# Where the expert activations are computed, and which PSUM banks hold the turned probabilities

**Trace summary.** How to read it: one execution, slowest core, us unless ns; L and a number is a source line. 1 busy time by engine, 2 the same in 40 slices (tenths; PEclk the granted TensorE clock), 3 DMA queues, 4 the chain that set the end, 5 groups by cost and what they waited for, 6 DMA issues and landing times. The chain is left out here.

```text
span 1993.8 us, 39276 instructions
## 1 busy us (share of the span) xinstructions
PE 1650.8 (83%) x11095; PEld 1133.2 (57%) x11095; DVE 1307.9 (66%) x3117; ACT 1076.3 (54%) x2031; POOL 580.2 (29%) x468
## 2 busy tenths in 40 slices
PE   4769979896777769999898999899769977888749
PEld 3647745564656645775676577577645633333448
DVE  4543367626999976665664666466568788888525
ACT  4123336435555546765674776577427654777403
POOL 2000011105888862432231332223111040000034
PEclk9869979988898889999999999999969977999859
DMA  1400000000000000000000000000040000000021
GB/s 46 178 1 1 0 1 1 1 1 1 1 1 1 1 1 1 2 1 2 2 0 3 1 1 1 2 2 0 2 145 1 1 1 0 1 1 1 1 76 50
DMA packets 14018, 26.50 MB, mean 13 GB/s; under 512 B 2115, under 2 KB 10504, under 8 KB 13087
## 3 DMA queue, kind: packets, MB, share of 16 engines
q1 hardware_dynamic: 12351, 21.34, 3.0%
q0 software_dynamic: 1504, 3.16, 0.5%
HBM read 18.31 MB, written 6.64 MB: 13 GB/s over the span
## 5 line engine op out<-in xcount | busy, mean ns | idle before, releaser
L1996 DVE COPY l2x_probsT<-ps 128x384 f32<-128x384 f32 x256 | 142.6, 557 | 190.4 <-PE ps L1820 188.4
L1925 ACT ACTIVATE product_keys<-ps,l2x_neg_max 128x589 f32<-128x589 f32 x256 | 192.8, 753 | 109.4 <-DVE l2x_neg_max L1990 55.8
L1416 POOL TENSOR_TENSOR l1f_sums<-l1f_sim 128x2048 f32<-128x2048 f32 x64 | 231.1, 3643 | 67.1 <-DVE l1f_sim L1498 38.0
L1435 PE MATMUL ps<-ident,l1f_chosen 128*128 128x128 f32 x1024 | 148.0, 294 | 68.2 <-DVE l1f_chosen L1533 47.3
L1990 DVE TENSOR_REDUCE l2x_neg_max<-ps 128x1 f32<-128x589 f32 x256 | 194.3, 760 | 11.1 <-PE ps L1804 11.1
L1477 ACT ACTIVATE ps<-l1f_sums,l1f_bias 128x1024 f32<-128x1024 f32 x128 | 142.9, 1118 | 92.8 <-DVE l1f_chosen L1533 74.7
L1820 PE MATMUL ps<-ident,product_keys 128*128 128x128 f32 (+1 forms) x1280 | 182.7, 273 | 6.0 <-DVE l2x_probsT L1996 3.4
L1729 POOL TENSOR_TENSOR l2x_q_low<-early_experts,l2x_q_high 64x512 fp32r<-64x512 f32 x128 | 162.8, 1272 | 84.4 <-ACT l2x_q_high L1899 69.4
L2573 DVE TENSOR_REDUCE l3f_neg_max<-ps 128x1 f32<-128x512 f32 x256 | 159.7, 682 | 30.5 <-PE ps L2484 30.5
L1435 PEld LDWEIGHTS ps<-ident,l1f_chosen 128*128 128x128 f32 x1024 | 121.8, 150 | 99.2 <-DVE l1f_chosen L1533 71.5
L1839 PE MATMUL ps<-l2x_probsT,product_keys 128*64 128x256 f32 (+1 forms) x1280 | 165.6, 389 | 3.1 <-ACT l2x_probsT L1933 3.1
(11 more groups left out here) (443 smaller groups left out, 3381.3 us busy)
## 6 DMA issues: line engine op xcount, KB each, us to landing
l3m_places<-w_l1f_up SPq DMA_DIRECT2D x1, 2955.5 KB, 11.3
l3m_rows<-l3m_places SPq DMA_DIRECT2D x5, 514.0 KB, 6.1
early_experts<-in_l0f_w SPq DMA_DIRECT2D x2, 1024.0 KB
early_experts<-in_l3f_w SPq DMA_DIRECT2D x1, 2048.0 KB, 7.8
product_keys<-in_l3f_w SPq DMA_DIRECT2D x1, 2048.0 KB, 12.3
product_keys<-in_l1f_wq SPq DMA_DIRECT2D x1, 1024.0 KB, 6.9
product_keys<-in_l1f_wqT SPq DMA_DIRECT2D x1, 1024.0 KB, 8.8
w_l1f_downT<-in_l1f_downT SPq DMA_DIRECT2D x1, 512.0 KB, 9.6
```

The lines of the kernel that those rows point to most:

```text
L1416: nc.gpsimd.tensor_tensor(sums[:, n % SUM_SLOTS].rearrange("p h (i j) -> p h i j", i=K), sim[:, t % 2, h:h + 2, :].unsqueeze(3).broadcast_ ...
L1435: ins = nc.tensor.matmul(TURNED[:, c * P:(c + 1) * P], chosen[:, n % CHOSEN_SLOTS, c * P:(c + 1) * P], k.ident[:], start=(h == 0 and c % 4 ...
L1925: nc.scalar.activation(probs[:, u % 2, :], S(u), ACT.Exp, bias=neg_max[:, u % 2:u % 2 + 1], accum_out=total[:, pair, i, j:j + 1]).then_inc ...
L1996: nc.vector.tensor_copy(turned_place(u)[:, 0:SPLIT, :], ps[:, 4, 0:SPLIT * P].rearrange("p (c n) -> p c n", n=P)).then_inc(dve_took, 1)
```

**Starting point.**

| what | value |
|---|---|
| time, median of 3 runs (lowest, highest) | 1991.82 us (1990.86, 1994.67) |
| the profiled execution: time, span | 1995.55 us, 1993.8 us |
| busy over the span: PE, DVE, ACT, POOL | 1650.8, 1307.9, 1076.3, 580.2 us |
| one gelu of a 128x512 piece (L1319) | 0.60 us |
| product-key loop, 473 to 777 us: DVE busy, PE clock | 273.84 of 304.00 us, 0.90 |
| last part of the fold block, 438 to 463 us: PE busy | 22.78 of 25.00 us |
| Perceiver, 1118 to 1250 us: PE, ACT, DVE, POOL busy, PE clock | 122.63, 91.78, 83.59, 40.59 of 132.00 us, 1.00 |
| Perceiver, PE idle before transposes L1820, sums L1839 | 6.0 us (3.4 of it for the DVE copy L1996), 3.1 us |

**Reference program.**

```python
def _L1_ffn_ref(x, ...):               # product keys: 8 heads, 1024 experts
    ...
    scores, pk = jax.lax.top_k(all_scores, TOPK)
    ...
    h = jnp.einsum('bnd,bnhkd->bnhk', x, wd)
    h = gelu_new(h)
    h = jax.nn.softmax(scores, axis=-1) * h
    out = jnp.einsum('bnhk,bnhkd->bnd', h, wu)

def _L2_xattn_ref(image_embeds, latents, ...):   # Perceiver: 16 heads of 64
    ...
    w = jnp.einsum('bhqd,bhkd->bhqk', q * scale, k * scale)   # 512 x 589 a head
    w = jax.nn.softmax(w.astype(jnp.float32), axis=-1).astype(q.dtype)
    out = jnp.einsum('bhqk,bhkd->bhqd', w, v)
```

**Modification.** In product keys only the first 8 of the 32 pieces stay in the fold block. The other 24 are computed in the loop, two in each of the tiles 0 to 11: TensorE multiplies them after the choice of head 1, into banks 2 and 3; ScalarE loads the gelu table after the exponentials of head 2, does two gelus, loads the exponential table and goes on with head 3. In these tiles VectorE ranks the next tile's keys after the choice of head 2 instead of before it. In Perceiver attention banks 4, 5 and 7 become a ring for the turned probabilities and the turned inverse: each unit takes two places in turn, ScalarE's two chunks first. VectorE takes the row maximum of unit u + 2 (and divides) ahead of its copy of unit u instead of behind it, and TensorE turns the inverse one unit later, ahead of that unit's transposes.

```diff
                 ins.then_inc(stats_ready, 1)
-                hidden(2, 9)
+                hidden(2, CH)
...
-                hidden(9, PIECES)
...
                 nc.scalar.preload_act_table_set("gelu_apprx_tanh_and_others")
-                for m in range(PIECES):
-                    b, c = divmod(m, CH)
+                for m in range(CH):
                     act.wait_ge(h_ready, m + 1)
-                    if b == B - 1:
-                        act.wait_ge(folded, 1)
-                    nc.scalar.activation(active(b)[:, c, :], ps[:, 6 + m % 2, :], ACT.Gelu_apprx_tanh).then_inc(h_active, 1)
+                    nc.scalar.activation(active(0)[:, m, :], ps[:, 6 + m % 2, :], ACT.Gelu_apprx_tanh).then_inc(h_active, 1)
                 nc.scalar.preload_act_table_set("natural_log_exp_and_others")
...
+        h_ready, h_active = fold_keys(k, sim_weights, sim_shift, active)
...
+        first_piece = {t: CH + 2 * t for t in range((B - 1) * CH // 2)}
...
+                def hidden(t):
+                    pe.wait_ge(chosen_ready, t * H + 2)
+                    for m in range(first_piece[t], first_piece[t] + 2):
+                        b, c = divmod(m, CH)
+                        nc.tensor.matmul(ps[:, 2 + m % 2, :], w["l1f_downT"][:, c * P:(c + 1) * P],
+                                         XNT[:, b * SEQ:(b + 1) * SEQ], start=True, stop=True).then_inc(h_ready, 1)
+
                 similarity(0)
                 similarity(1)
                 for t in range(T):
                     for h in range(H):
+                        if t in first_piece and h == 1:
+                            hidden(t)
                         turn_chosen(t, h)
                         if h == 2 and t >= 1:
...
+                def activate(t):
+                    nc.scalar.preload_act_table_set("gelu_apprx_tanh_and_others")
+                    for m in range(first_piece[t], first_piece[t] + 2):
+                        b, c = divmod(m, CH)
+                        act.wait_ge(h_ready, m + 1)
+                        nc.scalar.activation(active(b)[:, c, :], ps[:, 2 + m % 2, :], ACT.Gelu_apprx_tanh).then_inc(h_active, 1)
+                    nc.scalar.preload_act_table_set("natural_log_exp_and_others")
+                    act.wait_ge(h_active, first_piece[t] + 2)
+
                 top_exponentials(0)
                 log_totals(0)
                 for t in range(T):
                     for h in range(H):
                         exponentials(t, h)
+                        if t in first_piece and h == 2:
+                            activate(t)
...
                     b, i = divmod(t, NT)
+                    if i == 0:
+                        dve.wait_ge(h_active, CH * (b + 1))
                     nc.vector.tensor_tensor(mixed[:].rearrange("p (c n) -> p c n", c=CH), TURNED.rearrange("p (c n) -> p c n", c=CH),
                                             active(b)[:, :, i * P:(i + 1) * P], ALU.mult).then_inc(mixed_ready, 1)
...
                     choose(t, 1)
-                    if more:
+                    if more and t not in first_piece:
                         rank_keys(t + 1)
                     choose(t, 2)
+                    if t in first_piece:
+                        rank_keys(t + 1)
                     if more:
                         rank_pairs(t + 1)
                     choose(t, 3)
...
+        TURNED_BANKS = (4, 5, 7)
+        PLACES = 2 * U + 4
+        INVERSE_AT = {9: 3, PLACES // 2 + 9: PU + 3}
+
+        def place_of(u):
+
+            return 2 * u + 2 * sum(u > after for after in INVERSE_AT.values())
+
+        def turned_bank(place):
+            return ps[:, TURNED_BANKS[place % 3], :]
...
-                    def turn_probs(turn, u):
+                    def bank_free(turn, place, first):
+
+                        before = place - 3
+                        if before < 0:
+                            if first:
+                                return
+                            turn, before, first = turn - 1, before + PLACES, False
+                        if before in INVERSE_AT and not (first and before == 9):
+                            pair = 2 * turn + (0 if before == PLACES // 2 + 9 else -1)
+                            hold(pe, divided, 1 + b * HP + pair + 1)
+                        elif before in INVERSE_AT or before + 1 in INVERSE_AT:
+                            bank_free(turn, before, first)
+                        else:
+                            u = [v for v in range(U) if place_of(v) <= before][-1]
+                            hold(pe, dve_took if before % 2 else act_took, 1 + b * BU + turn * U + u + 1)
+
+                    def turn_probs(turn, u, first):
                         n = b * BU + turn * U + u
                         hold(pe, expd, 2 + n + 1)
-
-                        hold(pe, dve_took, n + 1)
-                        for c in range(CH):
-                            if c == SPLIT:
-                                hold(pe, act_took, n + 1)
-                            bank = 4 if c < SPLIT else 5
-                            at = (c if c < SPLIT else c - SPLIT) * P
-                            rows = P if c < NT else CTX
-                            ins = nc.tensor.transpose(ps[0:rows, bank, at:at + P], probs[:, u % 2, c * P:c * P + rows], k.ident[:])
-                            if c == SPLIT - 1 or c == CH - 1:
-                                ins.then_inc(turned, 1)
+                        for chunks, place in ((range(SPLIT, CH), place_of(u)), (range(SPLIT), place_of(u) + 1)):
+                            bank_free(turn, place, first)
+                            for c in chunks:
+                                at = (c - chunks[0]) * P
+                                rows = P if c < NT else CTX
+                                ins = nc.tensor.transpose(turned_bank(place)[0:rows, at:at + P], probs[:, u % 2, c * P:c * P + rows],
+                                                          k.ident[:])
+                            ins.then_inc(turned, 1)
...
-                    def turn_inverse(turn, pair):
+                    def turn_inverse(turn, pair, last=False):
                         hold(pe, widened, b * HP + turn * 2 + pair + 1)
-
-                        hold(pe, divided, b * HP + turn * 2 + pair + 1)
+                        if pair == 0:
+                            bank_free(turn, PLACES // 2 + 9, False)
+                        elif not last:
+                            bank_free(turn + 1, 9, False)
                         for i in range(NT):
-                            ins = nc.tensor.transpose(ps[:, 7, i * P:(i + 1) * P],
+                            ins = nc.tensor.transpose(turned_bank(9)[:, i * P:(i + 1) * P],
                                                       inverse_wide[:, pair, i].rearrange("p j d -> p (j d)"), k.ident[:])
                         ins.then_inc(inverse_turned, 1)
...
                     def body(turn, first, last):
                         for u in range(U):
                             ahead(scores, turn, u + 2, last)
-                            turn_probs(turn, u)
+                            if u == PU + 4:
+                                turn_inverse(turn, 0)
+                            elif u == 4 and not first:
+                                turn_inverse(turn - 1, 1)
+                            turn_probs(turn, u, first)
                             if u >= 4:
                                 sums(turn, u // 4 - 1, SUMMED[u % 4])
                             elif not first:
                                 sums(turn - 1, QUADS - 1, SUMMED[u % 4])
-                            if u == PU + 3:
-                                turn_inverse(turn, 0)
-                            elif u == 3 and not first:
-                                turn_inverse(turn - 1, 1)
                         if last:
                             sums(turn, QUADS - 1, range(CH))
-                            turn_inverse(turn, 1)
+                            turn_inverse(turn, 1, last)
...
                     def copy_last(turn, u):
-                        hold(act, turned, 4 + 2 * (b * BU + turn * U + u + 1))
+                        hold(act, turned, 4 + 2 * (b * BU + turn * U + u) + 1)
 
                         hold(act, summed, QUADS - 1 + b * (BU // 4) + turn * QUADS + u // 4)
                         out = turned_place(u)
                         nc.scalar.copy(out[:, SPLIT:CH, :],
-                                       ps[:, 5, 0:(CH - SPLIT) * P].rearrange("p (c n) -> p c n", n=P)).then_inc(act_took, 1)
+                                       turned_bank(place_of(u))[:, 0:(CH - SPLIT) * P].rearrange("p (c n) -> p c n",
+                                                                                                 n=P)).then_inc(act_took, 1)
...
                     def copy_first(turn, u):
-                        hold(dve, turned, 4 + 2 * (b * BU + turn * U + u) + 1)
```

(16 more changed lines are left out.)

**Forecast.** TensorE was taken to bound the fold block's end and Perceiver attention, VectorE the product-key loop. From 1991.8 us, minus 20 (product keys) and 28 (Perceiver attention), it predicted 1944 us, range 1924 to 1968.

**Outcome.** Faster: a run takes 2.4% less time than it did.

The changed kernel takes 1947.76 us (median of 4 runs, 1939.66 to 1948.98) against 1993.24 us before (4 runs): ratio 0.9756, 95% interval 0.9731 to 0.9782. The forecast was 1944 us. The profiled execution took 1947.61 us, its span is 1945.9 us.

What follows compares the result with a forecast made beforehand.

Steps and rivals of the forecast that it cites:

- 20 us in product keys: Product keys: 24.8 us removed at the end of the fold block, 5 us given back in the loop, net 20 us.
- 28 us in Perceiver attention: Perceiver attention: 28 us expected back of TensorE's 41 us idle ahead of scores, transposes and sums; ScalarE keeps some waits.
- The fold block, 24.8 us forecast: End of fold block, TensorE alone the path: 23.8 us after VectorE's last copy go, plus one earlier piece of 1.0 us.
- The loop, 5 us forecast: Product-key loop, VectorE setting the pace: twelve tiles each slip 0.2 to 0.6 us, more at low clock; 5 us given back.
- ScalarE's insertion: Loop, between heads 2 and 3: two 1.28 us table loads, two 0.60 us gelus, about 1 us product wait; 3.8 us exposable.
- the low clock: Product-key loop: each tile slips more than 0.2 to 0.6 us where the clock is low; no separate size given.
- an earlier exponential: Perceiver attention: row maximum of u + 2 no longer behind transposes and copy of u; exponential ends up to 0.8 us earlier.
- the end of the waits for copies: Perceiver attention: the ring takes the waits for copies away; no separate size given.
- The way to a slower kernel: Loop insertion of 3.8 us exposed in all twelve tiles, 45 us against 24.8; ring only moves TensorE's waits; 2012 us; slower 0.04.

**Why the prediction was right, and where its terms were off.**

The main cause of the measured 45.5 us is in Perceiver attention. VectorE takes the row maximum of unit u + 2 ahead of its copy of unit u (median start 0.27 us after the unit's first transpose, 1.14 us before), and a ring of three banks lets TensorE go on while that copy is late. ScalarE's idle time ahead of the exponentials fell from 109.4 to 26.9 us and TensorE's ahead of the scores from 31.6 to 14.1 us. With this part alone the kernel took 1960.58 us against 1995.01 for the kernel before beside it, and the stage went from 687.7 to 652.2 us. The product-key part alone, 24 of 32 pieces moved from the fold block into the loop, gave 1978.73 us.

The forecast was 1944 us, from 20 us in product keys and 28 us in Perceiver attention. The sum held by two misses in opposite directions, which is luck: in the profiled runs product keys brought 14.4 us (23.0 less in the fold block, 8.6 more in the loop) and Perceiver attention 35.4, and 1.9 us went elsewhere, where nothing was changed.

- **The fold block, 24.8 us forecast, 23.0 measured: right in kind, 1.8 us too much.** The forecast took out the 23.8 us from VectorE's last copy to the end of the table load, and one more piece ahead of that copy. The 23.8 us went. With the product-key part alone the block was 25.0 us shorter. In the profiled run of the whole change it was 23.0: there the last copy ended 0.8 us later in the block than before, and the matmuls that spread the shift row ahead of it ran at half clock, 2.07 us instead of 1.12.
- **The loop, 5 us forecast, 8.6 measured: right in kind, too small.** The forecast put ScalarE's insertion (two table loads, two gelus, the wait for the products) against the moment when VectorE needs head 3, and said 0.2 to 0.6 us too much per tile, more at low clock. Its own end times, 578.65 us against 578.49, give 0.16 us, and at full clock the slip measured is 0.13 us. The mis-sized term is the low clock, which it named without a price: in five of the twelve tiles TensorE ran at half clock during the products, which then took 3.50 to 3.78 us instead of 1.98, and VectorE waited 1.55 to 1.83 us each time, 8.5 us in all. The kernel before had half clock in the loop too (10 stretches, 64 us, against 7 and 48 us after), but its choices waited only 3.1 us for exponentials. With the table loads out of the loop the waits vanish (3.2 us in all) and the loop is 269.8 us long instead of 278.9; with one product per tile instead of two it is 274.9.
- **The price of a table load.** The Trainium skill, "ScalarE: Activation LUTs", section "What ACT_TABLE_LOAD costs", gives 1283 ns for the load and about 1380 ns for a drain, 2.66 us for every switch. This trace agrees with the first figure (1.28 us) and not with the second: the load at 542.28 us starts 0.02 us after the gelu's end, and the exponential starts at 543.58 us, within 0.02 us of the load's end. All twelve loads between a gelu and an exponential are like this one. Behind the twelve others ScalarE waits 1.2 to 2.3 us for the products, so they could hide a drain. The measurement decides. With 24 loads, an estimate from the page's drain would add 33 us to ScalarE's work.
- **Perceiver attention, 28 us forecast, 35.4 measured: the mechanism right, the size too small.** The forecast took TensorE's idle time ahead of scores, transposes and sums, 41 us, and expected 28 of it back. 22.2 us of it came back (40.7 to 18.5). Another 12.7 us came out of what the profile counts as TensorE's busy time, with the same 4240 matmuls of the same mean length. TensorE stopped 59 times in the stage instead of 131, and most of the 12.7 us is the end of the last record at each stop, 9.7 us before and nothing after (an estimate from the records' start times). At most 1.1 us is clock: 7.8 us of the stage were at half clock before, 5.6 after. The small rest was not isolated. So the idle time listed ahead of groups was too small a pool to size the gain from.
- **What each half is worth was in no term.** The forecast gave the row maximum's new place an earlier exponential and the ring the end of the waits for copies, and priced neither without the other. Each alone costs time. The new order with two banks: 2004.89 us, slower; TensorE's wait ahead of the scores fell from 31.6 to 6.2 us, and the one ahead of the transposes rose from 6.0 to 32.5, because the copy that frees the bank now comes behind a maximum of 0.76 us. The ring with the old order: 2020.13 us, slower still; ScalarE's wait ahead of the exponentials rose from 109.4 to 169.0 us, because the ring turns VectorE's chunks last, so that its copy starts 0.89 instead of 0.67 us after the first transpose and the maximum behind it 1.36 instead of 1.14 us. Together they save 35.5 us of the stage: the late copy holds nothing up any more (0.5 us idle ahead of the transposes). Which of the ring's parts this takes, the third bank or the new order of the chunks, was not tested apart.
- **The way to a slower kernel did not come.** The rival had ScalarE's whole insertion exposed in all tiles, at 2012 us. The waits were at most 1.83 us, in five tiles.

**What to carry to other kernels.**

When one engine serves two consumers in a loop, serve the one on the cycle first and see that the other's buffer has room for the delay in the same step: here the new order with the old buffers made the kernel slower by 0.5%, the ring of buffers with the old order by 1.2%, and both together made it 1.7% faster. Work moved from a serial stretch into a loop is worth the stretch minus what it pushes against the loop's limiting engine; count the moved products at half clock too, if the records of that loop show any, since 0.13 us a tile became 1.6 to 1.8 where it fell.

**What the runs showed of the hardware.**

- A table load placed by hand took 1.28 us, 24 times in the loop. Twelve of them stood between a gelu and an exponential, with 0.02 us or less on either side, and no drain showed.
- Two 128x512 products took 1.98 us at full granted clock and 3.60 us in a tile where it was at half for most of them. TensorE was busy 12.85 of the 17 us from 503 to 520 us, ahead of the stretch at half clock that began at 521.5 us.
- TensorE's busy time for the same 4240 matmuls was 635.3 us before, with 131 stops, and 622.6 after, with 59 stops, at clocks of 0.99 and 1.00, and the records were equally long. In this stage the busy time held part of the waiting.
